# Second cross attention: the second part of the next scores issued before the weighted sums, in steps two and three of each batch

### Which function is being tuned?

```python
def rms_norm(x, g):
    return x * jax.lax.rsqrt(jnp.mean(x * x, axis=-1, keepdims=True) + EPS) * g

def attention(q, k, v, kv_mask=None):
    s = jnp.einsum('bqhd,bkhd->bhqk', q, k) * SCALE
    if kv_mask is not None:
        s = jnp.where(kv_mask[:, None, None, :], s, jnp.float32(-1000000000.0))
    p = jax.nn.softmax(s, axis=-1)
    return jnp.einsum('bhqk,bkhd->bqhd', p, v)
...
q = rms_norm(x @ w_q.T + b_q, g_q).reshape(b, -1, HEADS, HEAD_DIM)
k = rms_norm(ctx_txt @ w_k.T + b_k, g_k).reshape(b, -1, HEADS, HEAD_DIM)
v = (ctx_txt @ w_v.T + b_v).reshape(b, -1, HEADS, HEAD_DIM)
...
img_x = attention(q, k_img, v_img)
txt_x = attention(q, k, v, kv_mask)
out = (txt_x + img_x).reshape(b, -1, DIM)
return out @ w_o.T + b_o
```

### Which lines change?

On TensorE, in steps 1 and 2 of a batch, part 1 of the scores of step `p+1` comes before `weigh(p-1)`, not behind it. On VectorE, `heads_out(p-1)`, which needs the result of `weigh(p-1)`, comes behind the two `evac_b`, not before them. The instructions are the same, and so are their shapes and their waits.

```diff
@@ VectorE, cross
                     recip(2 * p + 1)
-                    heads_out(p - 1)
                     if p < 3:
                         evac_b(2 * p + 2)
                         evac_b(2 * p + 3)
+                    heads_out(p - 1)
                     turned(p)
@@ TensorE, cross
                 for p in (1, 2):
                     scores(b, p + 1, 0, first)
+                    scores(b, p + 1, 1, first)
                     weigh(b, p - 1, first)
-                    scores(b, p + 1, 1, first)
                     turn(b, p)
                 weigh(b, 2, first)
```

### What does the profiler show before the change?

One profiled execution on the slowest core, in us unless ns is written; L12 is line 12 of the kernel. 1 busy time (PEld: TensorE's weight loads), 2 busy tenths in 40 slices (PEclk: granted clock), 3 DMA queues, 4 the chain that ended last, 5 costly groups with the idle time before them and its releaser, 6 DMA issues.

```text
span 2885.5 us, 38096 instructions
## 1 busy us (share of the span) xinstructions
PE 2666.2 (92%) x13172; PEld 1951.8 (68%) x13172; DVE 1244.9 (43%) x2535; ACT 1051.5 (36%) x2189; POOL 793.4 (27%) x585
## 2 busy tenths in 40 slices
PE   8999999997689999999799999999999898889696
PEld 5888888874467777767577777777877454435374
DVE  4433333336533333344264464455446263364243
ACT  4555555542311111122253554554455222225111
POOL 2444444430000000035524314403422331152101
PEclk9999999998789999999799999999999987999798
DMA  4222222216333443342111011011011220102322
GB/s 186 89 94 87 93 89 94 94 38 226 129 118 144 175 175 151 125 181 94 64 46 37 25 45 45 15 53 38 29 38 59 110 90 1 58 1 88 146 114 99
DMA packets 62717, 258.52 MB, mean 90 GB/s; under 512 B 7168, under 2 KB 15488, under 8 KB 57104
## 3 DMA queue, kind: packets, MB, share of 16 engines
q1 hardware_dynamic: 60048, 248.65, 23.1%
q0 software_dynamic: 2560, 8.39, 0.9%
HBM read 235.50 MB, written 29.38 MB: 92 GB/s over the span
## 4 chain that ended last, share of the span: by engine, by line
PE 59%; issue 23%; POOL 8%; DVE 6%; ACT 2%; DMA 1%; POOLq 0%; SPq 0%; DVEq 0%; ACTq 0%
PE PS L1793 10%; PE PS L1732 9%; PE PS L1733 8%; PE PS L1734 8%; PE PS L1810 5%; PE PS L1749 5%; POOL ARENA L648 2%; POOL split L133 2%; PE PS L2170 2%; PE PS L2329 2%; POOL ARENA L650 2%; PE PS L1852 1%; DVE ARENA L1695 1%; PE PS L1802 1%; DVE ARENA L1598 1%
## 5 line engine op out<-in xcount | busy, mean ns | idle before, releaser
L133 POOL TENSOR_TENSOR split<-ARENA,split 128x512 fp32r<-128x512 f32 (+2 forms) x241 | 401.9, 1669 | 1322.6 <-ACT split L935 481.5
L1732 PE MATMUL PS<-split 128*128 128x512 f32 (+5 forms) x1716 | 678.5, 395 | 30.4 <-POOL split L133 23.5
L1733 PE MATMUL PS<-split 128*128 128x512 f32 (+5 forms) x1716 | 661.6, 386 | 0.0
L1734 PE MATMUL PS<-split 128*128 128x512 f32 (+5 forms) x1716 | 660.7, 385 | 0.0
L1793 PEld LDWEIGHTS PS<-ARENA 128*128 128x128 f32 x1680 | 318.2, 191 | 129.0 <-issue 97.9
L1732 PEld LDWEIGHTS PS<-split 128*128 128x128 f32 (+3 forms) x1716 | 321.6, 187 | 123.9 <-issue 35.8
L1793 PE MATMUL PS<-ARENA 128*128 x1680 | 393.4, 377 | 0.0
L1733 PEld LDWEIGHTS PS<-split 128*128 128x128 f32 (+3 forms) x1716 | 321.9, 188 | 69.8 <-issue 6.1
L1734 PEld LDWEIGHTS PS<-split 128*128 128x128 f32 (+3 forms) x1716 | 321.5, 187 | 68.1 <-issue 0.9
L747 ACT ACTIVATE XNT<-PS 128x128 f32<-128x128 f32 (+1 forms) x210 | 57.9, 276 | 516.1 <-PE PS L1793 516.1
L1810 PE MATMUL PS<-ARENA,XNT 128*128 (+1 forms) x420 | 214.9, 594 | 0.0
(11 more groups left out here) (312 smaller groups left out, 3696.7 us busy)
## 6 DMA issues: line engine op xcount, KB each, us to landing
ARENA<-in_m0w SPq DMA_DIRECT2D x88, 768.0 KB, 9.5
ARENA<-in_ctx SPq DMA_DIRECT2D x104, 512.0 KB, 3.5
ARENA<-in_m1w SPq DMA_DIRECT2D x24, 768.0 KB, 9.1
ARENA<-in_ctx SPq DMA_DIRECT2D x16, 1024.0 KB, 4.8
sorted_m<-in_zeros SPq DMA_DIRECT2D x2, 3840.0 KB, 25.1
ARENA<-in_ctx SPq DMA_DIRECT2D x8, 640.0 KB, 3.8
ARENA<-sorted_m SPq DMA_DIRECT2D x18, 256.0 KB, 4.4
result_m<-ARENA SPq DMA_DIRECT2D x18, 256.0 KB, 2.0
```

The lines of the kernel that those rows point to most:

```text
L133: return eng.tensor_tensor(dst, src, hi.bitcast(F32), ALU.subtract)
L1732: M(out, a[0], b[0], start=start, stop=False)
L1733: M(out, a[0], b[1], start=False, stop=False)
L1734: return M(out, a[1], b[0], start=False, stop=stop)
```

### How fast was the old version?

| what | value |
|---|---|
| time, median of 3 runs (lowest to highest) | 2889.96 us (2887.16 to 2892.07) |
| the profiled execution: its time / its span | 2887.32 / 2885.5 us |
| mean granted TensorE clock | 0.957 |
| busy: PE / DVE / ACT / POOL | 2666.2 (92%) / 1244.9 (43%) / 1051.5 (36%) / 793.4 us (27%) |
| the chain that ended last: PE / issue / POOL / DVE / ACT | 59% / 23% / 8% / 6% / 2% |
| one batch's steps, 1596.00 to 1616.00 us: PE / DVE / ACT busy | 18.85 / 15.86 / 16.05 us |

### Did it help?

Change in run time: +2.7%.

The changed kernel takes 2969.19 us (median of 5 runs, 2966.14 to 2970.18) against 2889.52 us for the kernel before, measured beside it (2887.16 to 2892.07). The ratio is 1.0272, 95% interval 1.026 to 1.0283: 2.7% slower, about 80 us.

What follows compares the result with a forecast made beforehand. The prediction took TensorE to bound the kernel where the change acts. It added 52 us of idle gaps and 2 us at the transposes, with little coming back, for 2944 us, range 2932 to 2958.

Steps and rivals of the forecast that it cites:

- What the weighted sums had covered: TensorE between the score parts: `weigh` covered the wait for `evac_a`; moved, it leaves 3.3 us idle per step, 52 us.
- The transposes behind the weighted sums: `turn` directly behind `weigh` on TensorE: its fourth group waits for `heads_out`, 0.1 us a step, 2 us in all.
- Little comes back: Earlier `evac_b` starts no exponentials earlier; end-of-batch waits of 9.4 and 4.9 us stay; nothing else absorbs 6.6 us.
- The term that failed: the clock: On TensorE, if idle gaps also lower the granted clock, the change costs more; no size given.
- The strongest way to the other side: Earlier maxima let ScalarE run ahead: no gap before part 1, 14 us of waits vanish, about 2876 us; chance faster 0.03.

### Why the prediction missed its range though its direction was right

**Main cause of the outcome.** The kernel is 80 us slower because TensorE now stands idle between the two parts of the scores, 51.0 us in 16 waits of up to 3.3 us for VectorE to empty the banks, and because its granted clock falls to 0.50 in much of the work behind those gaps, which costs 28.7 us more. With a filling of 6 matmuls in each gap, whose result nothing reads, and VectorE as late as ever, the clock stayed at 1.00 and the kernel took 2942.1 us instead of 2969.2; with the weighted sums divided around part 1, so that the gaps were halved, 2918.8.

**What the weighted sums had covered: right.** The prediction took from the timeline that `weigh` filled just the time that `evac_a` needs, and forecast a gap of 3.3 us in 16 steps, 52 us. Measured: 3.26 and 3.11 us, 51.0 us. The gap's parts were right too: with `evac_a` put ahead of the reciprocals it fell to 2.55 us only.

**The transposes behind the weighted sums: right, a little small.** It gave 0.1 us a step for the wait on `heads_out`. The transposes, with that wait in them, took 3.27 us instead of 3.06, 0.2 a step and about 3 us in all instead of 2.

**Little comes back: right.** The waits at the end of a batch stayed, 8.9 and 5.0 us after 9.4 and 4.9.

**The term that failed: the clock.** The prediction said that a lower granted clock would cost more and that its rows didn't show it, and then gave it nothing in the sum and hardly anything in the range, which ended at 2958. It measured 28.7 us: part 1 and the weighted sums, 4.39 us at granted clock 1.00, took 6.0 to 7.5 us in 12 of 16 steps (6.00 at a mean clock of 0.72). That is a third of the loss. 2944 us, the forecast, is within 2 us of the time of the kernel whose gaps were filled: the sum was that of a kernel without this term. The wait itself came out as forecast, so the size of this one term took the time out of the range.

It could have been sized from the trace before, which holds gaps of this length between dense work at granted clock 1.00. Two of them:

```profile
1324.74 1.10 PE L2007 MATMUL PS<-ARENA,CONST 128*128 128x512 f32 x2 [3.26 <-POOL ARENA L610]
...
2247.93 14.54 PE L1749 MATMUL PS<-ARENA,XN 128*128 128x512 f32 x30 [3.14 <-DVE XN L1585]
```

And a stretch at the low clock behind each, with the granted clock third from the end:

```profile
1325.75:1329.15 3.40, 3.40 (x10) 2.63 (x9) 2.48 (x1) 0.69 (x1) 3.40 (x2) 0.50 0.00 0
2247.93:2250.78 2.85, 2.85 (x4) 1.29 (x5) 2.35 (x4) 0.00 (x0) 0.00 (x0) 0.50 0.00 0
```

Behind the first, matmuls of 128x512 are 0.43 us apart at 0.50 and 0.23 us apart once it is 1.00 again. So nearly half of these 3.40 and 2.85 us is lost, about 1.6 and 1.3 us. As an estimate, 16 such gaps cost 21 to 25 us, which with the forecast of 2944 gives 2965 to 2969. That this estimate comes so near is in part luck: the loss came in 12 of the 16 steps only, and was 2.4 us on average there.

**The strongest way to the other side** was that ScalarE would run ahead on earlier maxima. It did not: VectorE's first `recip` of the step waited 1.25 us for the exponentials, as before, and the gap opened in all 16 steps. The earlier maxima do count for something, though. With `heads_out` put back ahead of `evac_b`, they come late and the kernel took 2977.9 us, of which some 6 us are the later maxima's, by the length of the stage.

### What carries over to other kernels?

Before an independent block of TensorE work is moved from between two instructions, look at what the second waits for: here a block of 3.3 us stood in a hole of 3.3 us, and the order that looked like a detour cost nothing. A gap on a TensorE that is otherwise dense is to be priced twice, once as idle time and once by the slow work behind it: look in the same trace for gaps of that length and for the granted clock behind them. If a gap can't be closed, half of the moved work in it may save more than half of the loss (here 31 us instead of 80).

### What did the runs show of the hardware?

The low clock comes after the idle gap, not in it. The record shows 1.00 through 3.26 us of idleness and then an average of 0.70 and 0.72 in the work that follows, with 0.50 in parts of it. Whether a given gap brings it on varies. With the whole change it came behind 12 of 16 gaps of 3.11 to 3.26 us, behind the shorter ones more often than behind the longer; with only TensorE's order changed, behind all 8 gaps of 3.25 to 3.26 us and 7 of 8 of 2.55 to 2.65; with `evac_a` ahead of `recip`, behind 11 of 16 of 2.55. With the weighted sums divided, it came behind none of 16 gaps of 1.4 to 1.6 us, and with the filling of 6 matmuls behind none of 16 of 0.3 to 0.5. The loss was 1.6 to 3.2 us each time. Why a gap of 3.26 us left one step at 4.39 us and another at 6.00 us isn't shown by any run here.

A filler matmul of 128 rows by 256 columns took 0.45 us, 1.75 ns a column. Part 0 of the scores, four matmuls of 64 rows by 512 columns in 1.92 us, takes 0.94 ns a column. Two matmuls on different halves of the rows seem to run side by side; this was argued from the spacing, not tested. At part 0's rate 12 filler matmuls would take 2.9 us; in a kernel with 12 of them in each gap they took 5.4.
